# Opening of a differential-attention layer with experts: order of one weight load, of weight stores, and of the first evictions

## The chip, the cores and the metric

The kernel runs on one core of one Trainium2 chip. The metric is the device time of one execution in microseconds (us); lower is better. Everything is in float32; products are made of a high and a low part of each operand.

## The reference

The input X has 2 x 1024 tokens of 128 numbers. Each token is normalised; the normalised tokens go through an attention with 16 heads, whose weights are the difference of two softmaxes, and through a feed-forward part with one main network and two of eight experts chosen per batch. The sum with X is the output.

```python
xn = _layernorm(x, axis=-1)
# attention: H = 16 heads, D = 64
Q = einsum('bse,hec->bhsc', X, Wq) + bq ; K likewise ; V = einsum('bse,hed->bhsd', X, Wv) + bv
A1 = Q1 @ K1^T * s ; A2 = Q2 @ K2^T * s          # halves of Q and K
P = softmax(A1) - lam * softmax(A2)
O = P @ V ; Y = concat(O) @ Wo + bo ; layernorm(Y) * gamma + beta, times 0.2
# feed-forward: gate on the mean token
logits = mean(x, axis=1) @ w_gate + b_gate ; top 2 of 8 experts
out = a * main(x) + (1 - a) * sum of gate_w * expert(x)
x = x + attention(xn) + ffn(xn)
```

## The kernel before

The program has one instruction stream per engine and orders them by semaphores, all written out by hand. It has three parts: an opening (up to about 42 us), 256 steps of attention (32 pairs of batch and head, eight steps of 128 queries each), and the feed-forward part at the end. The change lies in the opening.

**Opening.** The tokens are normalised on VectorE and turned by TensorE into `xT_hi` and `xT_lo`. The queries and keys of head 0 are projected into PSUM; ScalarE takes their high parts (`q_hi`, `k_hi`), VectorE the low parts (`low_part`, lines 981 and 987, which count up `lo_done`). Then the values of all heads are made in parts: a part u is 128 tokens (u // 2) by 512 columns (eight heads), three matmuls on TensorE (line 568), 64 parts in all, 24 of them ahead of the first step (`V_EARLY`) and eight between the first steps. A part lands in one of a few PSUM banks in turn (`v_place`): u = 4 takes the bank of u = 0, u = 8 that of 4, u = 12 that of 8, u = 24 that of 20. A bank is emptied into the staging tile `pt` by VectorE, which adds the bias on the way (`evac_v`, line 1001), or, for every fourth part (u = 3, 7, 11, ...), by ScalarE without the bias (line 819), which GpSimd then adds (`bias_v`, line 503).

The staging tile holds eight groups of 128 tokens. SP stores group i = u // 2 into `v_scratch` in memory (`store_v`, line 326) when both of its parts are there; the group i + 8 may be written into its place only when that store has landed (`v_stored`).

**Weights.** For each head, SP loads the raw weights of queries and keys (`load_w`, line 303, three transfers), GpSimd splits them into high and low parts (`split_w`, lines 409 to 416), and SP stores the split parts for the second batch (`store_w`, line 308). Two heads are held at a time. In GpSimd's order the split of head 1 stands ahead of `start_y` (line 421, the copy that starts the accumulator) and of the bias adds.

**Gate.** VectorE adds up the row sums (line 1010) and forms the mean token (line 1012); TensorE multiplies it by the gate's weights (line 580) between parts 13 and 14; VectorE and ScalarE work out the two experts (lines 1016 to 1035).

**Steps.** In each step TensorE makes the scores of both softmaxes (line 597), VectorE the row maximum (line 1044), ScalarE the exponentials (line 838), VectorE the reciprocal sums, GpSimd scales and adds the two (lines 514 and 517), TensorE transposes the result (line 617), and every fourth step multiplies it by the values (line 633), which SP has loaded back from `v_scratch` (line 295).

SP's order around the change, before it:

```python
            sp.wait_ge(lo_done, 1)
            cross_q(0)
            load_w(1)
            ...
            for i in range(V_EARLY // 2):
                store_v(i)
                if i % 2 and i // 2 < NW:
                    store_w(i // 2)
                    load_w(i // 2 + 2)
```

Of the kernel before, what the change touches and what calls it, by code (L numbers as in the profile page):

```python
# [13 lines left out]
B, S, E = 2, 1024, 128  # L14
# [28 lines left out]
NW = 2  # L43
# [5 lines left out]
def build(nc, X, Wq, bq, Wk, bk, Wv, bv, Wo, bo, gamma, beta, lam,  # L49
# [5 lines left out]
    with ExitStack() as ctx:  # L55
# [3 lines left out]
        def sem(name):  # L59
            return ctx.enter_context(nc.semaphore(name))  # L60
# [82 lines left out]
        small_loaded, bias_loaded, rows_loaded = sem("small_loaded"), sem("bias_loaded"), sem("rows_loaded")  # L143
# [3 lines left out]
        xn_ready, xt_ps, xt_hi, xt_lo = sem("xn_ready"), sem("xt_ps"), sem("xt_hi"), sem("xt_lo")  # L147
# [20 lines left out]
        def after(eng, s, count):  # L168

            if not isinstance(count, int) or count > 0:  # L170
                eng.wait_ge(s, count)
# [38 lines left out]
        def by_act(u):  # L210


            return u < V_EARLY and u % 4 == 3
# [21 lines left out]
        def v_part(u):  # L235
            i, hv = divmod(u, 2)
            return v_st[:, i % TB, hv * BANK:(hv + 1) * BANK]

        def v_bank(u):
            return ps[:, v_place(u) * BANK:(v_place(u) + 1) * BANK]  # L240

        def xt_bank(i):


            bank = (6, 7, 2, 3)[i]
            return ps[:, bank * BANK:(bank + 1) * BANK]

        def raw_w(n, c0, c1):
            return wqk_raw[:, n % 2 * W_COLS + c0:n % 2 * W_COLS + c1]

        def w_of(part, n):
            return part[:, n % NW * W_COLS:(n % NW + 1) * W_COLS]
# [5 lines left out]
        def _(sp):  # L258
# [26 lines left out]
            def cross_q(par):  # L285


                cols = slice(par * S, (par + 1) * S)
                for part, crossed in ((q_hi, qx_hi), (q_lo, qx_lo)):
                    for half in range(2):  # L290
                        sp.dma_start(crossed[half * D:(half + 1) * D, cols].bitcast(F32),
                                     part[(1 - half) * D:(2 - half) * D, cols].bitcast(F32)).then_inc(q_crossed, 16)
# [7 lines left out]
            def load_w(n):  # L300
                after(sp, w_ready[n % NW], 32 * (n // NW))
                for col, src, cols in ((0, Wk, P), (P, Wk, D), (P + D, Wq, P)):
                    sp.dma_start(raw_w(n, col, col + cols), src[n, :, 0:cols]).then_inc(w_loaded[n % NW], 16)

            def store_w(n):
                sp.wait_ge(w_ready[n % NW], 32 * (n // NW + 1))
                for i, part in enumerate((wqk_hi, wqk_lo)):
                    sp.dma_start(w_scratch[2 * n + i, :, :], w_of(part, n).bitcast(F32)).then_inc(w_stored, 16)

            def reload_w(n):  # L310
                for i, part in enumerate((wqk_hi, wqk_lo)):
                    sp.dma_start(w_of(part, n).bitcast(F32), w_scratch[2 * (n - H) + i, :, :]).then_inc(w_ready[n % NW], 16)

            sp.wait_ge(lo_done, 1)
            cross_q(0)
            load_w(1)


            def store_v(i):

                for u in (2 * i, 2 * i + 1):
                    if by_act(u):
                        sp.wait_ge(v_added, u // 4 + 1)
                    else:
                        sp.wait_ge(*v_out(u))
                sp.dma_start(v_scratch[i, :, :], v_st[:, i % TB, :]).then_inc(v_stored[i % TB], 16)

            for i in range(V_EARLY // 2):
                store_v(i)
                if i % 2 and i // 2 < NW:  # L330
                    store_w(i // 2)
                    load_w(i // 2 + 2)

            for v in v_stored:
                sp.wait_ge(v, 16)
# [54 lines left out]
        def _(pool):  # L390
# [14 lines left out]
            def split_w(n):  # L405

                hi, lo = w_of(wqk_hi, n), w_of(wqk_lo, n)
                pool.wait_ge(w_loaded[n % NW], 48 * (n // NW + 1))
                pool.tensor_scalar(raw_w(n, 3 * D, W_COLS), raw_w(n, 3 * D, W_COLS), eighth, one, ALU.mult, ALU.mult)\
                    .then_inc(w_split, 1)  # L410
                after(pool, proj_mm, 2 * (n - NW) + 2)
                pool.wait_ge(w_split, 2 * n + 1)
                pool.tensor_scalar(hi, raw_w(n, 0, W_COLS), one, one, ALU.mult, ALU.mult)\
                    .then_inc(w_split, 1)
                pool.wait_ge(w_split, 2 * n + 2)
                pool.tensor_tensor(lo, raw_w(n, 0, W_COLS), hi.bitcast(F32), ALU.subtract).then_inc(w_ready[n % NW], 32)


            def start_y():
                pool.wait_ge(rows_loaded, 64)  # L420
                pool.tensor_copy(y3, gb_bc[:, 2 * E:3 * E].unsqueeze(1).to_broadcast([P, NT, E]))\
                    .then_inc(y_started, 1)
# [67 lines left out]
                .then_inc(w_ready[0], 32)  # L490
            pool.wait_ge(wv_split, 1)
            pool.tensor_tensor(wv_lo, wv_raw, wv_hi.bitcast(F32), ALU.subtract).then_inc(wv_split, 1)
            for n in range(1, NW):
                split_w(n)
            pool.wait_ge(xn_ready, 2 * B)
            start_y()

            def bias_v(first, end):
# [412 lines left out]
        def _(dve):  # L911
# [17 lines left out]
            def low_x(i):  # L929

                dve.wait_ge(xt_hi, i + 1)
                dve.tensor_tensor(xT_lo[:, i * BANK:(i + 1) * BANK], xt_bank(i),
                                  xT_hi[:, i * BANK:(i + 1) * BANK].bitcast(F32), ALU.subtract).then_inc(xt_lo, 1)
# [42 lines left out]
            def low_part(n, par, w, tile):  # L976

                dve.wait_ge(hi_done, 2 * n + 1 + w)
                if w == 0:
                    cols = slice(par * S, (par + 1) * S)  # L980
                    dve.scalar_tensor_tensor(out=q_lo[:, cols], in0=tile, scalar=bias_now[par][:, 0:1],
                                             in1=q_hi[:, cols].bitcast(F32), op0=ALU.add, op1=ALU.subtract)\
                        .then_inc(lo_done, 1)
                else:
                    for half in range(2):
                        cols = slice(par * S + half * BANK, par * S + (half + 1) * BANK)
                        lo = dve.scalar_tensor_tensor(out=k_lo[:, cols], in0=tile[:, half * BANK:(half + 1) * BANK],
                                                      scalar=bias_now[par][:, 1 + half:2 + half],
                                                      in1=k_hi[:, cols].bitcast(F32), op0=ALU.add, op1=ALU.subtract)
                    lo.then_inc(lo_done, 1)  # L990

            def evac_v(first, end):

                for u in range(first, end):
                    i, hv = divmod(u, 2)
                    if by_act(u):
                        continue
                    dve.wait_ge(v_mm, u + 1)
                    if hv == 0:
                        after(dve, v_stored[i % TB], 16 * (i // TB))  # L1000
                    dve.tensor_tensor(v_part(u), v_bank(u), bv_bc[:, hv * BANK:(hv + 1) * BANK], ALU.add)\  # L1001
                        .then_inc(v_evac, 1)


            low_part(0, 0, 0, slot[0])
            low_part(0, 0, 1, slot[2])
            low_x(2)
            low_x(3)

            dve.tensor_tensor(mean_tok, rowsum[:, 0:4:2], rowsum[:, 1:4:2], ALU.add).then_inc(route, 1)  # L1010
            dve.wait_ge(route, 1)
            dve.tensor_scalar(mean_tok, mean_tok, 1.0 / S, None, ALU.mult).then_inc(route, 1)
            dve.wait_ge(rows_loaded, 64)
            evac_v(0, 12)
            dve.wait_ge(route_mm, 1)
            dve.tensor_tensor(logit, ps[0:B, 2 * BANK:2 * BANK + NEXP], bg_bc, ALU.add).then_inc(route, 1)
            dve.wait_ge(route, 3)
# [171 lines left out]
```

## Time and profile before

| what | value |
|---|---|
| median of 3 runs | 1168.79 us (1168.78 to 1169.16) |
| profiled execution, its own time | 1167.64 us |
| its span, first to last instruction | 1165.7 us |
| granted TensorE clock, mean | 0.999 of full speed |
| busy share of the span: TensorE | 96% |
| VectorE | 78% |
| ScalarE | 82% |
| GpSimd | 84% |

The profile is of one execution; its times are counted from the start of the span. The shares are means over stages with different limits, so what the opening costs is read from the opening alone.

### The profile page before, as it was taken

The numbers are of one execution on the slowest core, as the hardware profiler recorded it, in microseconds if no ns is written. First come the engines' busy times: TensorE is split into PE (matmuls) and PEld (weight loads), VectorE is DVE, ScalarE is ACT, GpSimd is POOL, SyncE is SP. The second block draws the span as 40 slices with busy tenths as digits, with TensorE's granted clock in tenths as the row PEclk, the third lists the DMA queues.
The fourth block names the chain that finished last, engine by engine and source line by source line (L and its number), as shares of the span: only waits on it lengthen the run. The fifth ranks groups of instructions, "written<-read, shape, count | busy, mean of one in ns | idle before, by whom it ended". The sixth has DMA issues, their size and how long they took to land.

```text
span 1165.7 us, 27852 instructions
## 1 busy us (share of the span) xinstructions
PE 1121.7 (96%) x9730; PEld 775.1 (66%) x9730; DVE 903.6 (78%) x1572; ACT 955.4 (82%) x1722; POOL 977.9 (84%) x607
## 2 busy tenths in 40 slices
PE   5899999999999999999999999999999999998898
PEld 4666666666666666666666666666666666665697
DVE  7888888888888888888888888888888888875610
ACT  3598889898889988888988888888889888986432
POOL 2799999999999999999998999999898888996000
PEclk9999999999999999999999999999999999999999
DMA  8733522222221122222212211222222122100000
GB/s 202 290 87 83 126 58 50 62 62 62 62 58 38 45 62 57 56 67 56 56 45 56 53 33 38 57 56 56 56 56 57 45 56 55 28 22 1 1 19 19
DMA packets 76440, 71.28 MB, mean 61 GB/s; under 512 B 43381, under 2 KB 65397, under 8 KB 76405
## 3 DMA queue, kind: packets, MB, share of 16 engines
q1 hardware_dynamic: 75396, 70.65, 23.4%
q8 instruction: 19, 0.31, 0.1%
q10 hardware_dynamic: 880, 0.19, 0.1%
q14 instruction: 17, 0.13, 0.0%
q0 software_dynamic: 128, 0.01, 0.0%
HBM read 22.59 MB, written 14.68 MB: 32 GB/s over the span
## 4 chain that ended last, share of the span: by engine, by line
PE 67%; ACT 22%; issue 6%; DVE 3%; DMA 1%; ACTq 1%; SPq 0%; DVEq 0%
PE ps L633 21%; PE ps L597 19%; ACT work L838 12%; PE ps L617 11%; PE ps L550 9%; ACT p_mix L838 6%; PE ps L726 3%; ACT pt L860 3%; PE ps L713 2%; PE ps L568 1%; PE ps L645 1%; ACT small L792 1%; DMA v_scratch<-pt 0%; DVE pt L1001 0%; DVE p_mix L957 0%
## 5 line engine op out<-in xcount | busy, mean ns | idle before, releaser
L1044 DVE TENSOR_REDUCE small<-ps 128x1 f32<-128x1024 f32 x512 | 613.5, 1219 | 159.2 <-PE ps L597 159.2
L517 POOL TENSOR_TENSOR p_mix<-p_mix,work 128x1024 f32<-128x1024 f32 x256 | 608.9, 2378 | 21.4
L860 ACT ACTIVATE pt<-ps 128x512 f32<-128x512 f32 x512 | 306.9, 599 | 122.4 <-PE ps L617 120.4
L617 PE MATMUL ps<-ident,p_mix 64*128 64x64 f32 x4096 | 351.2, 226 | 4.1 <-issue 2.2
L514 POOL TENSOR_SCALAR work<-work,small 128x1024 f32<-128x1024 f32 x256 | 308.2, 1204 | 43.6 <-DVE small L1074 41.1
L617 PEld LDWEIGHTS ps<-ident,p_mix 64*128 64x128 f32 x4096 | 303.9, 139 | 51.9 <-issue 32.7
L838 ACT ACTIVATE p_mix<-ps,small 128x1024 f32<-128x1024 f32 x256 | 286.5, 1119 | 3.9 <-DVE small L1044 3.9
L838 ACT ACTIVATE work<-ps,small 128x1024 f32<-128x1024 f32 x256 | 285.2, 1114 | 0.2
L633 PE MATMUL ps<-pt,v_h 128*64 128x512 f32 x1024 | 248.1, 605 | 0.7 <-ACT pt L860 0.7
L597 PE MATMUL ps<-k_hi,q_hi 64*128 64x512 f32 x512 | 226.6, 443 | 4.1 <-ACT p_mix L838 3.5
L597 PE MATMUL ps<-k_hi,q_lo 64*128 64x512 f32 x512 | 224.7, 439 | 0.0
L597 PE MATMUL ps<-k_lo,q_hi 64*128 64x512 f32 x512 | 206.6, 403 | 0.0
L597 PE MATMUL ps<-k_hi,qx_hi 64*128 64x512 f32 x512 | 196.5, 460 | 1.3 <-ACT p_mix L838 1.3
L597 PEld LDWEIGHTS ps<-k_hi,q_hi 64*128 64x128 f32 x512 | 94.3, 184 | 137.4 <-ACT p_mix L838 70.6
L597 PE MATMUL ps<-k_lo,qx_hi 64*128 64x512 f32 x512 | 172.6, 397 | 0.0
L597 PE MATMUL ps<-k_hi,qx_lo 64*128 64x512 f32 x512 | 170.4, 392 | 0.0
L633 PEld LDWEIGHTS ps<-pt,v_h 128*64 128x64 f32 x1024 | 62.3, 136 | 94.2 <-issue 93.3
L597 PEld LDWEIGHTS ps<-k_hi,q_lo 64*128 64x128 f32 x512 | 94.4, 184 | 0.0
L597 PEld LDWEIGHTS ps<-k_lo,q_hi 64*128 64x128 f32 x512 | 94.0, 184 | 0.2
L597 PEld LDWEIGHTS ps<-k_lo,qx_hi 64*128 64x128 f32 x512 | 91.6, 185 | 3.0
L597 PEld LDWEIGHTS ps<-k_hi,qx_hi 64*128 64x128 f32 x512 | 81.8, 189 | 17.8 <-ACT work L838 8.1
L597 PEld LDWEIGHTS ps<-k_hi,qx_lo 64*128 64x128 f32 x512 | 92.9, 187 | 0.9
(137 smaller groups left out, 1212.8 us busy)
## 6 DMA issues: line engine op xcount, KB each, us to landing
qx_hi<-q_hi SPq DMA_DIRECT2D x64, 256.0 KB, 3.8
qx_lo<-q_lo SPq DMA_DIRECT2D x64, 256.0 KB, 4.7
v_scratch<-pt SPq DMA_DIRECT2D x16, 512.0 KB, 4.8
v_h<-v_scratch SPq DMA_DIRECT2D x32, 256.0 KB, 3.1
w_scratch<-wqk_hi SPq DMA_DIRECT2D x16, 160.0 KB, 1.8
w_scratch<-wqk_lo SPq DMA_DIRECT2D x16, 160.0 KB, 1.9
wqk_hi<-w_scratch SPq DMA_DIRECT2D x16, 160.0 KB, 2.2
wqk_lo<-w_scratch SPq DMA_DIRECT2D x16, 160.0 KB, 2.3
```

Source lines behind the costliest of these rows:

```text
L514: pool.tensor_scalar(e2, e2, l_inv[:, 2 * km + 1:2 * km + 2], l1_neg[:, km % 4:km % 4 + 1], ALU.mult, ALU.mult).then_inc(scaled, 1)
L517: pool.tensor_tensor(e1, e1, e2, ALU.add).then_inc(mix_done, 1)
L550: mm = pe.matmul(into[:, half * BANK:(half + 1) * BANK], wt[:, col:col + P], a[:, bass.ds(t0 + half * BANK, BANK)], start=j == 0, stop=j == 2)
L568: mm = pe.matmul(v_bank(u), a[:, i * P:(i + 1) * P], w[:, hv * BANK:(hv + 1) * BANK], start=j == 0, stop=j == 2)
L597: return pe.matmul(slot[SLOT[k, s]][:, half * BANK:(half + 1) * BANK], (ax if half else a)[rows, q0:q0 + P], b[rows, k0 + half * BANK:k0 + ...
L617: mm = pe.transpose(pt_ps[:, c * D:(c + 1) * D], p_mix[rows, col:col + P], ident[rows, rows])
L633: mm = pe.matmul(o_ps[half * D:(half + 1) * D, :], vh4[:, (kb // 2) % 2, c, :], pt4[:, kb % 2, c, :], start=c < 2, stop=c >= KC - 2, skip_ ...
L713: mm = pe.matmul(slot[u % 3][:, half * BANK:(half + 1) * BANK], w[set_][:, c * P:(c + 1) * P], a[:, t0:t0 + BANK], start=j == 0, stop=j == 2)
L726: mm = pe.matmul(out_ps, hidden[u % 4][:, t * P:(t + 1) * P], w24[:, 0 if f == 0 else TOPK * b + f, c, :], start=i == 0 and t % 4 == 0, st ...
L838: act.activation((p_mix, e2_buf)[s][:, k % 4 * S:(k % 4 + 1) * S], slot[SLOT[k, s]], ACT.Exp, bias=neg_max[:, m:m + 1], scale=1.0, accum_o ...
L860: act.activation(pt4[:, kb % 2, :, j * P + half * D:j * P + (half + 1) * D], pt_ps.rearrange("p (c q) -> p c q", c=KC), ACT.Copy).then_inc ...
L1044: dve.tensor_reduce(neg_max[:, m:m + 1], slot[SLOT[k, s]], AX.X, ALU.max, negate=True)\
```

## The change

Three edits, one in each of three instruction streams, and a fourth line that goes with the first.

1. SP loads head 1's weights ahead of its wait for the low queries, no longer behind the crossing of the queries. In GpSimd's stream the wait for the normalised tokens, which stood ahead of `start_y`, stands ahead of the split of head 1.
2. SP issues the stores of the weights of heads 0 and 1, and the loads of heads 2 and 3, behind all twelve early value stores, no longer behind the second and the fourth.
3. VectorE evicts the value parts 0 and 1 between the low queries and the low keys, the parts 2, 4, 5 and 6 directly behind the low keys, and only 8, 9 and 10 behind the means.

```diff
+            load_w(1)
             sp.wait_ge(lo_done, 1)
             cross_q(0)
-            load_w(1)
...
             for i in range(V_EARLY // 2):
                 store_v(i)
-                if i % 2 and i // 2 < NW:
-                    store_w(i // 2)
-                    load_w(i // 2 + 2)
+            for i in range(NW):
+                store_w(i)
+                load_w(i + 2)
...
+            pool.wait_ge(xn_ready, 2 * B)
             for n in range(1, NW):
                 split_w(n)
-            pool.wait_ge(xn_ready, 2 * B)
             start_y()
...
             low_part(0, 0, 0, slot[0])
+            dve.wait_ge(rows_loaded, 64)
+            evac_v(0, 2)
             low_part(0, 0, 1, slot[2])
+            evac_v(2, 8)
             low_x(2)
             low_x(3)
...
-            dve.wait_ge(rows_loaded, 64)
-            evac_v(0, 12)
+            evac_v(8, 12)
             dve.wait_ge(route_mm, 1)
```

VectorE's order from the normalising of the second batch (line 957) to the gate's logits, before the change; `pt<-ps,o_t` are evictions of value parts, `q_lo` and `k_lo` the low parts of head 0, `xT_lo` those of the tokens, and the two `small<-small 128x2` are the sum of the row sums and the mean.

```order
L957 TENSOR_SCALAR p_mix<-x_all,small 128x128 x8
L981 SCALAR_TENSOR_TENSOR q_lo<-ps,small,q_hi 128x1024
L987 SCALAR_TENSOR_TENSOR k_lo<-ps,small,k_hi 128x512 x2
L932 TENSOR_TENSOR xT_lo<-ps,xT_hi 128x512 x2
L1010 TENSOR_TENSOR small<-small 128x2
L1012 TENSOR_SCALAR small<-small 128x2
L1001 TENSOR_TENSOR pt<-ps,o_t 128x512 x9
L1016 TENSOR_TENSOR small<-ps,small 2x8
```

The same place of VectorE's order after the change (the lines behind 1003 are two higher or more):

```order
L957 TENSOR_SCALAR p_mix<-x_all,small 128x128 x8
L981 SCALAR_TENSOR_TENSOR q_lo<-ps,small,q_hi 128x1024
L1001 TENSOR_TENSOR pt<-ps,o_t 128x512 x2
L987 SCALAR_TENSOR_TENSOR k_lo<-ps,small,k_hi 128x512 x2
L1001 TENSOR_TENSOR pt<-ps,o_t 128x512 x4
L932 TENSOR_TENSOR xT_lo<-ps,xT_hi 128x512 x2
L1013 TENSOR_TENSOR small<-small 128x2
L1015 TENSOR_SCALAR small<-small 128x2
L1001 TENSOR_TENSOR pt<-ps,o_t 128x512 x3
L1018 TENSOR_TENSOR small<-ps,small 2x8
```

Six of the nine evictions that stood behind the mean now stand ahead of it, two of them ahead of the low keys.

SP's order from the last load of the main network to the last early value stores, before the change; `qx` are the crossed queries, `wqk_raw` the raw weights of a head, `v_scratch<-pt` the value stores and `w_scratch` the stores of split weights.

```order
L279 DMA b_bc<-in_L_ffn_b2m 128x128
L291 DMA qx_hi<-q_hi 64x1024 x2
L291 DMA qx_lo<-q_lo 64x1024 x2
L303 DMA wqk_raw<-in_L_attn_Wk 128x128
L303 DMA wqk_raw<-in_L_attn_Wk 128x64
L303 DMA wqk_raw<-in_L_attn_Wq 128x128
L326 DMA v_scratch<-pt 128x1024 x2
L308 DMA w_scratch<-wqk_hi 128x320
L308 DMA w_scratch<-wqk_lo 128x320
```

After the change the same place of SP's order reads:

```order
L279 DMA b_bc<-in_L_ffn_b2m 128x128
L303 DMA wqk_raw<-in_L_attn_Wk 128x128
L303 DMA wqk_raw<-in_L_attn_Wk 128x64
L303 DMA wqk_raw<-in_L_attn_Wq 128x128
L291 DMA qx_hi<-q_hi 64x1024 x2
L291 DMA qx_lo<-q_lo 64x1024 x2
L326 DMA v_scratch<-pt 128x1024 x12
L308 DMA w_scratch<-wqk_hi 128x320
L308 DMA w_scratch<-wqk_lo 128x320
```

The three loads of head 1 moved ahead of the crossed queries, and all twelve early value stores follow one another, with the first store of weights behind them. The order on TensorE and ScalarE is the same as before.

## Rows read from the trace of the kernel before

**Rows 1.** Busy time of each engine by stage; last: clock, DMA share, GB/s.

```profile
core 0: us, PE busy (x) PEld busy (x) DVE busy (x) ACT busy (x) POOL busy (x), PEclk, DMA share, GB/s
16.00:42.00 26.00, 22.24 (x102) 16.35 (x102) 20.64 (x50) 9.40 (x21) 10.06 (x9) 1.00 0.65 191
...
300.00:500.00 200.00, 196.76 (x1778) 133.80 (x1777) 164.84 (x282) 177.63 (x326) 190.12 (x119) 1.00 0.22 57
46.00:48.00 2.00, 2.00 (x11) 1.31 (x10) 2.00 (x5) 0.63 (x1) 0.37 (x1) 1.00 1.03 408
```

**Rows 2.** TensorE in order of time: start, us, what [idle before, releaser].

```profile
23.90 0.49 PE L568 MATMUL ps<-k_hi,xT_hi 128*128 128x512 f32 x1 [1.73 <-DVE pt L1001]
...
30.90 0.20 PE L580 MATMUL ps<-small 128*2 128x8 f32 x2
...
38.86 0.49 PE L597 MATMUL ps<-k_hi,q_hi 64*128 64x512 f32 x1
...
40.13 0.39 PE L597 MATMUL ps<-k_lo,q_hi 64*128 64x512 f32 x1
...
69.83 1.94 PE L633 MATMUL ps<-pt,v_h 128*64 128x512 f32 x8
```

**Rows 3.** VectorE in order of time, same columns.

```profile
20.36 1.40 DVE L987 SCALAR_TENSOR_TENSOR k_lo<-ps,small,k_hi 128x512 fp32r<-128x512 f32 x2
21.68 1.28 DVE L932 TENSOR_TENSOR xT_lo<-ps,xT_hi 128x512 fp32r<-128x512 f32 x2
...
23.15 3.79 DVE L1001 TENSOR_TENSOR pt<-ps,o_t 128x512 f32<-128x512 f32 x6
...
31.46 3.33 DVE L1001 TENSOR_TENSOR pt<-ps,o_t 128x512 f32<-128x512 f32 x5
36.53 0.69 DVE L1001 TENSOR_TENSOR pt<-ps,o_t 128x512 f32<-128x512 f32 x1 [1.75 <-DMA v_scratch<-pt]
...
37.32 1.19 DVE L1024 TENSOR_SCALAR small<-small 2x8 f32<-2x8 f32 x1
...
40.31 1.93 DVE L1001 TENSOR_TENSOR pt<-ps,o_t 128x512 f32<-128x512 f32 x3 [0.74 <-DMA v_scratch<-pt]
42.16 2.34 DVE L1044 TENSOR_REDUCE small<-ps 128x1 f32<-128x1024 f32 x2
44.92 1.29 DVE L1001 TENSOR_TENSOR pt<-ps,o_t 128x512 f32<-128x512 f32 x2 [0.42 <-DMA v_scratch<-pt]
```

**Rows 4.** The chain that ended last, in order of time: start, us, what.

```profile
37.37 2.85 DMA v_scratch<-pt
```

**Rows 5.** SP's queue in order of time: start and length of DMA issues.

```profile
3.00 4.73 SPq L267 DMA_DIRECT2D o_t<-in_L_attn_bv  x1
...
17.39 0.65 SPq L279 DMA_DIRECT2D b_bc<-in_L_ffn_b2m  x1
...
23.37 1.68 SPq L303 DMA_DIRECT2D wqk_raw<-in_L_attn_Wk  x2
25.09 0.46 SPq L303 DMA_DIRECT2D wqk_raw<-in_L_attn_Wq  x1
25.67 7.75 SPq L326 DMA_DIRECT2D v_scratch<-pt  x2
...
50.29 1.01 SPq L295 DMA_DIRECT2D v_h<-v_scratch  x1
```

**Rows 6.** GpSimd in order of time, same columns as rows 2.

```profile
27.74 0.45 POOL L409 TENSOR_SCALAR wqk_raw<-wqk_raw,small 128x128 f32<-128x128 f32 x1 [11.77 <-DMA wqk_raw<-in_L_attn_Wq]
...
31.73 5.04 POOL L503 TENSOR_TENSOR pt<-pt,o_t 128x512 f32<-128x512 f32 x4
37.20 1.29 POOL L503 TENSOR_TENSOR pt<-pt,o_t 128x512 f32<-128x512 f32 x1 [0.43 <-ACT pt L819]
```

**Rows 7.** VectorE beside GpSimd late in the span, in order of time.

```profile
1068.45 0.69 DVE L1064 TENSOR_TENSOR q_lo<-w_raw,q_hi 128x512 fp32r<-128x512 f32 x1 [0.24 <-ACT q_hi L849]
...
1068.32 1.73 POOL L514 TENSOR_SCALAR work<-work,small 128x1024 f32<-128x1024 f32 x1 [1.25 <-DVE small L1074]
```

**Rows 8.** Page, costliest groups: busy, mean ns of one | idle before.

```profile
L514 POOL TENSOR_SCALAR work<-work,small 128x1024 f32<-128x1024 f32 x256 | 308.2, 1204 | 43.6 <-DVE small L1074 41.1
```

## The prediction

> **What bounds the kernel now.** The first view is the table by stages [rows 1]: in the steady part TensorE is busy 196.76 of 200 us, so a step lasts as long as its matmuls and only a shorter TensorE step or an earlier start can move the end. The change touches no matmul. The question is therefore when the steady part begins. In the opening, from 16 to 42 us, TensorE is busy 22.24 of 26 us, VectorE 20.64, and each waits for something else in turns.
>
> The second view is the order of time on each engine. TensorE starts u = 4 (a value part: 128 tokens, half of the heads) at 23.90 after 1.73 us of waiting for VectorE [rows 2], because u = 4 takes the PSUM bank of u = 0, and VectorE empties u = 0 only at 23.15 [rows 3]. VectorE then waits three times for a transfer out of the staging tile: 1.75 us ahead of 36.53, 0.74 ahead of 40.31, 0.42 ahead of 44.92 [rows 3]. The third view, the chain of waits, says what was late behind 40.31: the store issued at 37.37, which landed 2.85 later [rows 4].
>
> Why 37.37? SP's own queue shows it [rows 5]. The first two value stores lie at 25.67 with 7.75 us over both: the second needs u = 3, which ScalarE copies and GpSimd finishes with the bias. GpSimd starts that work at 31.73, because it stands behind the split of head 1's weights (from 27.74, after 11.77 us of waiting for the load) and the copy into the accumulator [rows 6]; the load was issued by SP at 23.37 to 25.55 [rows 5]. After the second store SP issues the stores of head 0's weights and the loads of head 2's, and the third value store follows at 37.37. So three queues in a row make VectorE late, and the first row maximum starts at 42.16 [rows 3].
>
> **The change part by part.** I follow the opening with the new orders; all times are in the profiled execution.
>
> *Load ahead of the low queries.* SP is free at 18.04 and the low queries are ready at about 20.45 [rows 3, 5]. The three issues took 1.68 and 0.46 us, so they fit: 18.05 to about 20.2, Wq issued near 19.7. Ahead of 27.74 its landing took 2.65 from the issue at 25.09 [rows 5, 6], so it lands near 22.35, and GpSimd's run from the split to the first bias add (27.74 to 31.73, 3.99 us) starts there: the adds begin at 26.35 instead of 31.73. Four took 5.04 us, 1.26 each [rows 6]. The second store can go at 27.6 instead of 33.4. The crossed queries are issued from 20.45 as before.
>
> *Weights' stores behind the value stores.* Nothing stands between the value stores now. The third needs u = 4 and 5 only, so it goes about half a microsecond behind the second, at 28.1. When all 16 DMA engines are full they move 408 GB/s [rows 1], so 512 KB take 1.3 us; behind the second store (27.6 plus 2.85, 30.5) the third to fifth land near 31.8, 33.1 and 34.4. I cost this edit at nothing elsewhere: it puts the weights' stores, the loads of heads 2 and 3 and the load of the first values later in the queue, which now ends at 50.29 with that load; the first use of those values is at 69.83 [rows 2, 5], 19 us of cover. Without that cover each SP microsecond would cost one.
>
> *Two parts evicted sooner.* An eviction takes 3.79/6 = 0.63 us. VectorE: low queries to 20.45, u = 0 and 1 to 21.7, low keys 1.32 more to 23.05 (they now come 1.3 later; u = 6, which needs their bank, reaches TensorE at 23.2, since a part takes 7.0/10 = 0.69 with the short gap at 30.90 left out [rows 2]), u = 2, 4, 5, 6 to 25.55, the two low halves of x and the two small means (21.68 to 23.15, 1.47 [rows 3]) to 27.05. u = 4 starts at 21.9, directly behind u = 3. What is late next is u = 12: it needs the bank of u = 8, evicted only behind the means, at 27.7. TensorE would reach it at 27.35.
>
> *A price that must be added.* The mean of the tokens is a TENSOR_SCALAR of 128x2 from SBUF to SBUF. Before the change GpSimd was idle then; now it adds biases. The one such row beside GpSimd's work is 37.32: 2x8 elements take 1.19 us and end at 38.51, with the add that GpSimd began at 37.20 ending at 38.49 [rows 3, 6]. So such an instruction is held to the end of GpSimd's. Here it comes at 27.0 and the running add lasts from 26.35 to 27.6: 0.6 us. Bounds: 0 if GpSimd is between instructions or narrow ones are spared, 1.26 for a whole add; if the hold outlasts one add, the run ends with its third at 30.1, 3.1 us. I take 0.6, the nearest row. The longer bounds are rivals.
>
> A rule speaks for more. The Trainium skill, "SBUF — State Buffer", section "Who interferes with whom", says that a VectorE instruction with two SBUF inputs contends with a GpSimd instruction that reads SBUF and that whichever comes second waits until the first is done. The sum of the row sums, one instruction ahead of the mean, is of that kind. In this trace a subtraction of two SBUF tiles at 1068.45 came 0.13 after GpSimd began; it took 0.69, the time of an eviction of the same size, and GpSimd's took 1.73 instead of the 1.20 of its mean [rows 7, 8]. So the one that came first paid, and the trace disagrees for that pair. By the row the hold is 0.6; by the rule both small instructions are held, and that is the first rival below.
>
> *The sum.* u = 8 is evicted by 28.3, u = 12 starts at 28.4 instead of 23.90 + 8 x 0.685 = 29.4: **1.0 earlier**, and so is all up to the gate's matmul (30.90) and the five evictions from 31.46 [rows 2, 3]. u = 18 follows them at 33.75 instead of 36.53, since its store landed at 30.5: ready at 34.4 instead of 37.2, **2.8 earlier**. The gate's small work took from 37.14 to 39.57; without its held instruction 1.4, with one held for part of a bias add about 2.1: to 36.5 (35.8 to 36.8). u = 20 to 22 without a DMA wait (1.93 [rows 3]): to 38.4. TensorE meanwhile runs u = 14 to 23 from 30.05 without waiting: to 36.95, and the first scores 38.86 - 36.95 = 1.9 earlier. Twelve matmuls of a step's scores last from 38.86 to 40.52 [rows 2]; the first tile is whole near 1.4, at 38.35. So the first row maximum begins at 38.4 instead of 42.16: **3.75 earlier**. TensorE and VectorE arrive there within 0.1 us of each other, so a term of either alone hardly shortens it. The third wait, 0.42 ahead of 44.92, goes too (its store lands near 34.4, needed at 40.7); as the wait is on the path only until TensorE's own work takes over, I count 0.3. Together **4.0 us** (3.75 + 0.3, rounded; 4.6 with no hold at the mean). From there on each step waits for the one ahead of it, and TensorE's steady part starts and ends that much sooner.
>
> The profiled execution took 1167.64 (span 1165.7 and 1.94 around it); the median of the runs is 1168.79, 1.15 more. 1167.64 - 4.0 = 1163.6 in a profile, and **1164.8** as a median. A measurement of this kernel tells about 0.2%, 2.3 us, from no change.
>
> **The rivals.**
> - *Both small instructions are held*, the sum to 27.6 and the mean through the next add to 28.85: 1.85 instead of 0.6. TensorE's u = 12 is then 0.25 later than before, but the three DMA waits are still gone: 4.0 - 1.25 = 2.75, **1166.0**. For it: the rule; against it: the row of 1068.45.
> - *The change does only a part*: the mean is held through the whole run of adds (3.1), or the value stores land late because six of them, 3.1 MB, now fall between 27.6 and 33. 4.0 - 2.5 = 1.5, **1167.3**. For it: GpSimd's adds follow each other without a gap; the DMA engines are full from 46 to 48 [rows 1]. Against it: each landing has 2 us or more to spare.
> - *Slower: SP is held at the load.* It is in order, and an issue that finds no room lasts: that of bv took 4.73 us [rows 5]. If all three of the load did, SP would reach the crossed queries at 32.2 and the first value store at 35.1; it lands at 38.0, the second at 39.2, 2.7 later than now, and the row maximum comes at 43.9: 1.7 late, less 0.3, **1170.2**. It decides once the three issues last over about 10 us. Against it: the same three issues lasted 2.14 together at 23.37 and 25.09 [rows 5].
>
> **How the numbers follow.** Forecast (a hold up to one add) 0.61, still shorter 0.03; both held 0.18; a part 0.14; slower 0.04. The range is 1163.7 to 1167.3: it reaches from no hold at the mean with a little more (1164.2 less 0.5 for the gate's work) over the first rival to the second's value. It leaves out the slower rival, about half of the second and the tail below. Faster by over 0.2% takes in the forecast, the tail and most of the first rival, whose 2.75 lies just past the bound: 0.77; within 0.2%: 0.19; slower: 0.04.
>
> **What the profile would show.** GpSimd's split of head 1 at 22 to 23 and its first bias add near 26.4; u = 4 directly behind u = 3 on TensorE, and a new wait of about 1 us ahead of u = 12; the mean's TENSOR_SCALAR lasting 0.2 to 1.4 us; no wait of VectorE or ScalarE for a transfer out of the staging tile; the first row maximum near 38.4; the steady part unchanged at 98% TensorE. The prediction is wrong if the load lands as late as before, if the mean is held longer than one add, or if the steps after 42 us were waiting for something that does not move with the opening.

## The result, and the profile after

| | before | changed |
|---|---|---|
| median of 16 runs each | 1168.99 us | 1166.2 us |
| profiled execution, its own time | 1167.64 us | 1164.61 us |
| its span | 1165.7 us | 1162.7 us |

The ratio is 0.9975, 95% interval 0.9965 to 0.9985. Three of the 16 runs of the kernel before took 1327 to 1474 us; the ratio leaves them out, and without them its median is 1168.79. So the change is 2.6 us shorter by the medians and 2.9 by the ratio, where 4.0 were forecast. The forecast of 1164.8 is 1.4 under the median; the first rival, both small instructions of the mean held, gave 1166.0.

Times of single spans spread by several microseconds for a reason that lies late in the program (last section). The opening is therefore compared by two starts: that of the first row maximum (42.16 before, [rows 3]) and that of step 3's, the first after all early values (54.13 before). A step behind it waits for the one ahead. The low queries, which come ahead of all that an edit moves on VectorE, start between 19.17 and 19.43 in these profiles, so a difference under 0.3 between two of them says little.

VectorE after the change, in order of time (start, us, what, [idle before, releaser]):

```profile
26.58 0.58 DVE L1013 TENSOR_TENSOR small<-small 128x2 f32<-128x2 f32 x1
27.19 1.20 DVE L1015 TENSOR_SCALAR small<-small 128x2 f32<-128x2 f32 x1
...
31.19 3.98 DVE L1001 TENSOR_TENSOR pt<-ps,o_t 128x512 f32<-128x512 f32 x6
...
35.86 1.27 DVE L1031 TENSOR_TENSOR small<-small 2x1 f32<-2x1 f32 x1
37.61 1.86 DVE L1001 TENSOR_TENSOR pt<-ps,o_t 128x512 f32<-128x512 f32 x3
39.41 2.33 DVE L1046 TENSOR_REDUCE small<-ps 128x1 f32<-128x1024 f32 x2
41.67 1.27 DVE L1001 TENSOR_TENSOR pt<-ps,o_t 128x512 f32<-128x512 f32 x2
...
50.85 1.23 DVE L1046 TENSOR_REDUCE small<-ps 128x1 f32<-128x1024 f32 x1 [0.29 <-PE ps L597]
```

The three waits for a transfer out of the staging tile (1.75, 0.74 and 0.42 in [rows 3]) are gone: the evictions at 31.19, 37.61 and 41.67 have no bracket. The first row maximum starts 2.75 earlier, step 3's 3.28. Two small instructions stand out. The sum of the row sums, two numbers in each of 128 partitions, takes 0.58, and the mean behind it 1.20; about 0.16 is their time when nothing stands in the way (below).

GpSimd in the same stretch:

```profile
21.86 0.45 POOL L409 TENSOR_SCALAR wqk_raw<-wqk_raw,small 128x128 f32<-128x128 f32 x1 [5.78 <-DMA wqk_raw<-in_L_attn_Wq]
...
25.85 3.87 POOL L503 TENSOR_TENSOR pt<-pt,o_t 128x512 f32<-128x512 f32 x3
...
35.83 1.29 POOL L503 TENSOR_TENSOR pt<-pt,o_t 128x512 f32<-128x512 f32 x1 [1.43 <-ACT pt L819]
```

The split starts 5.9 earlier than in [rows 6], and three bias adds of 1.29 or less follow one another from 25.85. The first ends at 25.85 + 1.29 = 27.14. The second by itself:

```profile
27.10 1.27 POOL L503 TENSOR_TENSOR pt<-pt,o_t 128x512 f32<-128x512 f32 x1
```

It ends at 28.37. The sum (26.58 + 0.58 = 27.16) and the mean (27.19 + 1.20 = 28.39) end on VectorE at the same two moments. The 2x1 instruction at 35.86 ends with the add that began at 35.83.

TensorE where it starts u = 12, and the chain of waits from there on:

```profile
29.04 0.50 PE L568 MATMUL ps<-k_hi,xT_hi 128*128 128x512 f32 x1 [1.32 <-DVE pt L1001]
```

```profile
28.39 0.60 DVE pt L1001
...
29.04 1.66 PE ps L568 x6
...
30.83 7.01 PE ps L568 x30
37.84 1.60 PE ps L597 x12
...
44.69 1.86 PE ps L597 x10
```

Before, the chain went through VectorE, SP's queue and two landings between 31 and 45. Now it stays on TensorE from 29.04 to past 46.5, so whatever lies between the mean and u = 12 sets the opening's end.

The table by stages (columns as in [rows 1]) has the opening with TensorE busy 23.79 of 26 us (22.24 before) and the steady part as it was:

```profile
16.00:42.00 26.00, 23.79 (x112) 17.57 (x110) 24.61 (x54) 10.89 (x24) 11.49 (x11) 1.00 0.91 312
300.00:500.00 200.00, 196.76 (x1774) 133.35 (x1774) 165.18 (x283) 178.40 (x326) 190.20 (x119) 1.00 0.22 55
```

SP's queue has the early value stores in one piece, and the first load of values 3.9 earlier than in [rows 5]:

```profile
23.58 16.65 SPq L326 DMA_DIRECT2D v_scratch<-pt  x12
...
46.35 0.38 SPq L295 DMA_DIRECT2D v_h<-v_scratch  x1
```

### The profile page after: what moved, and what is told of

The parts are those of the page before. It is cut to its first block, busy times and chain, and to the rows that moved or that the text cites. A ratio compares the mean times of both kernels' runs of the same rounds, so it can differ in the third digit from the quotient of the medians.

```text
span 1162.7 us, 27852 instructions
## 1 busy us (share of the span) xinstructions
PE 1121.5 (96%) x9730; PEld 775.2 (67%) x9730; DVE 904.8 (78%) x1572; ACT 955.3 (82%) x1722; POOL 977.8 (84%) x607
## 4 chain that ended last, share of the span: by engine, by line
PE 67%; ACT 22%; issue 6%; DVE 3%; ACTq 1%; DMA 0%; DVEq 0%; SPq 0%
PE ps L633 21%; PE ps L597 19%; ACT work L838 12%; PE ps L617 11%; PE ps L550 9%; ACT p_mix L838 6%; ACT pt L860 3%; PE ps L726 3%; PE ps L713 2%; PE ps L568 1%; ACT small L792 1%; PE ps L645 0%; DVE pt L1001 0%; DMA x_all<-in_L_attn_X 0%; ACTq L792 0%
```

## The experiments

Edit 1 is the load ahead of the low queries, edit 2 the weights' stores behind the value stores, edit 3 the earlier evictions. Every ratio is to the kernel before on the same chip (medians of different rows may come from different chips); "step 3" is the start of its row maximum in the profile.

| run | ratio, 95% interval | median | step 3 |
|---|---|---|---|
| the change | 0.9975, 0.9965 to 0.9985 | 1166.2 | 50.85 |
| load_alone (1) | 0.9986, 0.9975 to 0.9997 | 1168.25 | 51.17 |
| stores_alone (2) | 0.9988, 0.9980 to 0.9997 | 1167.99 | 54.86 |
| evictions_alone (3) | 0.9991, 0.9982 to 1.0000 | 1168.44 | 53.31 |
| load_and_evictions (1, 3) | 0.9979, 0.9967 to 0.9991 | 1166.04 | 50.53 |
| stores_and_evictions (2, 3) | 0.9986, 0.9975 to 0.9996 | 1167.43 | 52.39 |
| mean_early | 0.9960, 0.9944 to 0.9976 | 1164.66 | 49.44 |
| mean_narrow | 0.9954, 0.9936 to 0.9973 | 1163.76 | 49.50 |
| mean_early_x_late | 0.9961, 0.9947 to 0.9975 | 1164.48 | 49.35 |

Drops of TensorE's clock late in the program (last section) spread the medians too, so the runs are also compared at one granted clock. At a mean of 0.999 of full speed the kernel before took 1168.0 us (medians 1168.09 of eight runs and 1167.95 of nine), evictions_alone 1167.47, stores_alone 1166.85, load_alone 1165.48 (one run), load_and_evictions 1164.73, the change 1164.52, mean_narrow 1163.29 and mean_early 1163.12 (medians of two to four runs each). Their gains, 0.5, 1.2, 2.5, 3.3, 3.5, 4.7 and 4.9, follow those at step 3 (0.82, -0.73, 2.96, 3.60, 3.28, 4.63 and 4.69) within 0.5, with stores_alone as the one exception. So what is won in the opening arrives at the end.

### load_alone

```diff
+            load_w(1)
             sp.wait_ge(lo_done, 1)
             cross_q(0)
-            load_w(1)
```

(and `pool.wait_ge(xn_ready, 2 * B)` ahead of the split, as in the change.)

> The kernel before with the first edit alone: head 1's weights are loaded ahead of the low queries (and GpSimd waits for the normalised tokens ahead of the split). Theory A, the late load is the root of the three waits for the staging tile: GpSimd's bias adds begin near 25.9 instead of 31.73, the value stores follow, VectorE's three DMA waits (1.75, 0.74, 0.42 us) vanish although the weights' stores still stand between the value stores. The mean of the tokens, at 22.9, now meets GpSimd's split and is held up to 0.9. The row maximum of step 3 begins 2.0 us earlier with that hold, 2.9 without (54.13 before, 50.85 with the whole change); the span 1.8 to 2.7 shorter. Theory B, the block of weight transfers between the value stores is the root: SP still spends about 3.9 us on each block, the third value store is still late, the waits of 0.74 and 0.42 stay, the gain is at most 1.

VectorE:

```profile
31.48 4.01 DVE L1001 TENSOR_TENSOR pt<-ps,o_t 128x512 f32<-128x512 f32 x6
...
37.94 1.86 DVE L1001 TENSOR_TENSOR pt<-ps,o_t 128x512 f32<-128x512 f32 x3
...
51.17 1.22 DVE L1044 TENSOR_REDUCE small<-ps 128x1 f32<-128x1024 f32 x1 [0.29 <-PE ps L597]
```

One edit alone takes away all three transfer waits and brings step 3 forward by 2.96 of the 3.28. The mean lies before 23.2 here, where the second instruction of GpSimd's split ends (23.00) and the third has not begun (23.14), and is not held (0.15 and 0.17 long). With the load early no wait is left, so the late load was the cause, as forecast; for the two later waits it is not the only cure, as the next run shows. The median is only 1.05 shorter, less than the 1.8 that were expected at the least: one of its twelve runs had a mean clock of 0.999, where eight of the 33 before had it.

### stores_alone

```diff
             for i in range(V_EARLY // 2):
                 store_v(i)
-                if i % 2 and i // 2 < NW:
-                    store_w(i // 2)
-                    load_w(i // 2 + 2)
+            for i in range(NW):
+                store_w(i)
+                load_w(i + 2)
```

> The kernel before with the second edit alone: the stores of weights and the loads of heads 2 and 3 behind all twelve early value stores. Theory A (the late load is the root): the second value store still waits for GpSimd's add at 33.0, so the wait of 1.75 ahead of 36.53 stays whole; only the waits of 0.74 and 0.42 go; step 3's row maximum about 1.0 us earlier, the span 0.7 to 1.0 shorter. Theory B (the block of weight transfers is the root): most of the change's 3.0 us, 2 or more.

VectorE, then the chain:

```profile
38.29 0.69 DVE L1001 TENSOR_TENSOR pt<-ps,o_t 128x512 f32<-128x512 f32 x1 [3.23 <-DMA v_scratch<-pt]
...
54.86 1.23 DVE L1044 TENSOR_REDUCE small<-ps 128x1 f32<-128x1024 f32 x1 [0.29 <-PE ps L597]
```

```profile
33.38 4.81 DMA v_scratch<-pt
```

The waits of 0.74 and 0.42 are gone, as both theories had it. The wait ahead of u = 18 grew from 1.75 to 3.23, which I had not expected: the store issued at 33.38 landed after 4.81, where the one at 37.37 in [rows 4] took 2.85. That further value stores follow it at once is not the reason by itself. In stores_and_evictions below the same stores follow at the same distances, and the second landed like this:

```profile
33.25 2.62 DMA v_scratch<-pt
```

Why this one landed late stays open. TensorE ran out of work for 1.98, and its granted clock then went down to the lower level (columns as in [rows 1]):

```profile
38.00:40.00 2.00, 0.97 (x3) 0.78 (x4) 1.68 (x3) 0.60 (x1) 1.05 (x1) 0.83 1.02 406
40.00:42.00 2.00, 2.00 (x7) 1.17 (x7) 1.86 (x11) 0.20 (x1) 0.23 (x1) 0.50 1.02 406
```

So step 3 is 0.7 later in this profile, not earlier. The median is 1.3 us shorter. The profiled execution took 1170.51, the longest of the eleven (from 1166.78 on), and at a mean clock of 0.999 three runs are 1.2 shorter than the kernel before, near the 0.7 to 1.0 of theory A. So the late landing and the drop are probably not in most executions; that is not shown, as the trace is of this one alone.

### evictions_alone

```diff
             low_part(0, 0, 0, slot[0])
+            dve.wait_ge(rows_loaded, 64)
+            evac_v(0, 2)
             low_part(0, 0, 1, slot[2])
+            evac_v(2, 8)
...
-            dve.wait_ge(rows_loaded, 64)
-            evac_v(0, 12)
+            evac_v(8, 12)
```

> The kernel before with the third edit alone: value parts 0 and 1 evicted ahead of the low keys, 2 to 6 ahead of the means. Both theories: TensorE's wait of 1.73 ahead of u = 4 goes and u = 12 starts near 27.8 instead of 29.4, since GpSimd is idle when the mean is taken and nothing holds it. Theory A: all of this is given back at the wait for the second value store, which still lands near 36.5, and the first row maximum stays at 42.2: no change in the span, within 0.3 us. Rival C, the evictions carry the gain by themselves: 1.5 us or more shorter.

VectorE:

```profile
36.03 0.69 DVE L1001 TENSOR_TENSOR pt<-ps,o_t 128x512 f32<-128x512 f32 x1 [2.93 <-DMA v_scratch<-pt]
...
53.31 1.23 DVE L1046 TENSOR_REDUCE small<-ps 128x1 f32<-128x1024 f32 x1 [0.28 <-PE ps L597]
```

The 1.73 that u = 4 had waited is gone, and VectorE waits longer ahead of u = 18: 2.93 instead of 1.75. Step 3 gains 0.8, more than the 0.3 allowed for, and the median 0.1%, with 1.0000 at the edge of the interval. Without the early load the evictions run into the same store.

### load_and_evictions and stores_and_evictions

The same edits 1 and 3 together, without 2; and 2 and 3 together, without 1.

> The whole change without its second edit: the stores of weights stay between the value stores. Theory A: with the load early no value store is late enough to be waited for (the third lands near 34, needed at 37.6; the fifth near 38, needed at 41.7), so the opening is that of the whole change: first row maximum near 39.4, step 3's near 50.9, span 1162.7 within 0.3. Theory B: the waits of 0.74 and 0.42 come back, about 1 us of the 3.0 is lost.

> The whole change without its first edit: the load of head 1's weights stays behind the crossed queries, GpSimd's order is that of before. Theory A, the late load is the root: the second value store still waits for GpSimd's add near 33.0, lands 3.1 to 4.8 later, and VectorE waits for it 2 to 5 us ahead of u = 18; step 3's row maximum no earlier than 53, the span 1 us shorter than before or less. Theory B, the load only helps where the weights' stores are in the way: 2 us or more of the 3 remain.

VectorE of the first, with 1 and 3:

```profile
26.60 0.21 DVE L1013 TENSOR_TENSOR small<-small 128x2 f32<-128x2 f32 x1
26.85 1.21 DVE L1015 TENSOR_SCALAR small<-small 128x2 f32<-128x2 f32 x1
...
50.53 1.23 DVE L1046 TENSOR_REDUCE small<-ps 128x1 f32<-128x1024 f32 x1 [0.28 <-PE ps L597]
```

and of the second, with 2 and 3:

```profile
35.97 0.69 DVE L1001 TENSOR_TENSOR pt<-ps,o_t 128x512 f32<-128x512 f32 x1 [2.90 <-DMA v_scratch<-pt]
...
52.39 1.22 DVE L1046 TENSOR_REDUCE small<-ps 128x1 f32<-128x1024 f32 x1 [0.29 <-PE ps L597]
```

Without edit 2 the kernel is as short as the whole change (1166.04 against 1166.2, step 3 even 0.32 earlier): edit 2 adds nothing that can be seen beside edit 1. GpSimd's adds began 0.34 sooner in this profile, so the sum came near the end of the first add and lasted only 0.21; the two small instructions lost 0.06 + 1.04 = 1.10 instead of 1.46, and step 3 is earlier by about that difference. Without edit 1 the wait ahead of u = 18 is back with 2.90, and half of step 3's gain is gone. Step 3 was expected there no earlier than 53 and a gain of 1 us at most; it came at 52.39, and the median is 1.4 shorter, so theory A missed by about half a microsecond. Theory B's 2 did not come either.

### mean_early

The whole change, with the two small instructions of the mean moved between the evictions of u = 0 and u = 1, where GpSimd is still idle:

```diff
-            evac_v(0, 2)
+            evac_v(0, 1)
+            dve.wait_ge(xt_hi, 4)
+            dve.tensor_tensor(mean_tok, rowsum[:, 0:4:2], rowsum[:, 1:4:2], ALU.add).then_inc(route, 1)
+            dve.wait_ge(route, 1)
+            dve.tensor_scalar(mean_tok, mean_tok, 1.0 / S, None, ALU.mult).then_inc(route, 1)
+            evac_v(1, 2)
```

> The changed kernel with one move: the sum of the row sums and the mean are taken between the evictions of parts 0 and 1, near 21.1, while GpSimd is idle (it begins at 21.86). Theory A, these two small instructions are held by GpSimd's bias adds and the hold delays u = 12 and all of TensorE's work behind it: both last 0.15 to 0.17 there, u = 12 starts near 27.8 instead of 29.04, step 3's row maximum near 49.6 instead of 50.85, the span 1.2 us shorter than with the change (1161.5 against 1162.7 at a full clock). Rival D, VectorE or ScalarE takes over as the bound once TensorE is earlier (the first row maximum came 0.06 ahead of the end of VectorE's evictions): less than 0.5 of the 1.2 arrives.

VectorE:

```profile
21.10 0.15 DVE L1009 TENSOR_TENSOR small<-small 128x2 f32<-128x2 f32 x1
21.29 0.17 DVE L1011 TENSOR_SCALAR small<-small 128x2 f32<-128x2 f32 x1
...
49.44 1.23 DVE L1048 TENSOR_REDUCE small<-ps 128x1 f32<-128x1024 f32 x1 [0.28 <-PE ps L597]
```

Both take 0.32 together instead of 1.78, and step 3 comes 1.41 sooner than in the change: the whole hold of 1.46 had gone through to TensorE. Head 1's weights landed late in this execution, and the split began at 24.33 instead of 21.86; no transfer wait came back. The next two runs, with the split at 21.98 and 21.97, have the same step 3, so that is not what was won.

### mean_narrow

The whole change, with the mean left in its place, but written as one instruction per batch on one number per partition, the second number coming in as the instruction's scalar:

```diff
-            dve.tensor_tensor(mean_tok, rowsum[:, 0:4:2], rowsum[:, 1:4:2], ALU.add).then_inc(route, 1)
-            dve.wait_ge(route, 1)
-            dve.tensor_scalar(mean_tok, mean_tok, 1.0 / S, None, ALU.mult).then_inc(route, 1)
+            for b in range(B):
+                dve.tensor_scalar(mean_tok[:, b:b + 1], rowsum[:, 2 * b:2 * b + 1], rowsum[:, 2 * b + 1:2 * b + 2],
+                                  1.0 / S, ALU.add, ALU.mult).then_inc(route, 1)
```

> The changed kernel with the mean made in place, between the low halves of x and the eviction of u = 8, by two TENSOR_SCALAR instructions of 128x1 (one SBUF tensor and a pointer scalar each) instead of a TENSOR_TENSOR and a TENSOR_SCALAR of 128x2. GpSimd is adding biases at that time as before. Theory A1, what is held is an instruction that reads two SBUF tensors or two columns at once: each lasts 0.13 to 0.2, u = 12 starts near 27.8, step 3's row maximum near 49.6, the span 1.2 us shorter than with the change. Theory A2, any VectorE instruction that reads SBUF alone is held: they last as long as before the edit (1.2 or more together) and the times stay those of the change, 29.0 and 50.9.

VectorE, then GpSimd:

```profile
26.71 0.33 DVE L1014 TENSOR_SCALAR small<-small 128x1 f32<-128x1 f32 x2
...
49.50 1.23 DVE L1046 TENSOR_REDUCE small<-ps 128x1 f32<-128x1024 f32 x1 [0.28 <-PE ps L597]
```

```profile
25.98 3.90 POOL L503 TENSOR_TENSOR pt<-pt,o_t 128x512 f32<-128x512 f32 x3
```

At the same place, in the middle of GpSimd's first add, these two take 0.33 together. So it is the form of the instruction that was held, not the place alone. The steps of the changed kernel show the same, VectorE first and GpSimd below:

```profile
47.64 0.14 DVE L1075 RECIPROCAL small<-small 128x2 f32<-128x2 f32 x1
47.71 0.18 DVE L1076 TENSOR_SCALAR small<-small 128x1 f32<-128x1 f32 x1
```

```profile
45.63 2.39 POOL L517 TENSOR_TENSOR p_mix<-p_mix,work 128x1024 f32<-128x1024 f32 x1
```

Of these two kinds 136 and 108 began 0.2 us or more into an instruction of GpSimd with over 0.3 us of it left, and none was held. What was held, here and below, is TENSOR_TENSOR with two inputs in SBUF, even of one column (2x1 at 35.86), and TENSOR_SCALAR of two columns or eight.

This is the shortest kernel of all, 0.9954 of the one before; its interval overlaps that of the change, but step 3 is 1.35 earlier.

### mean_early_x_late

mean_early, with the two low halves of x (`low_x`) moved behind all of the first evictions as well, so that u = 12's bank is free sooner; TensorE gets a wait for them ahead of the gate's matmul.

```diff
-            low_x(2)
-            low_x(3)
             evac_v(8, 12)
+            low_x(2)
+            low_x(3)
```

> The changed kernel with the mean early, as in the run mean_early, and the two low halves of x of the second batch behind the evictions of parts 8, 9 and 10 (TensorE's gate matmul then waits for these halves too). Theory A: u = 12 finds its bank free and starts near 27.4, the wait ahead of it is gone, TensorE runs from u = 2 to the steps without a wait; step 3's row maximum near 49.2, the span 1.6 us shorter than with the change, near 1161. Rival D: VectorE's gate work and the hold at its TENSOR_TENSOR of 2x1 end the row maxima later, and no more than mean_early gives arrives.

Step 3 starts at 49.35, 0.09 sooner than in mean_early, which is within what the profiles differ by; 0.4 was expected. With the hold gone there was nothing left to win ahead of u = 12: TensorE does not wait there in mean_early either.

### port_probe

The change, with one small VectorE instruction behind the second row maximum of every step, on a constant tile that nothing waits for: a sum with two SBUF inputs in even steps, a product with one in odd steps. Over 256 steps they meet GpSimd's instructions at all distances.

```diff
+                    if k % 2:
+                        dve.tensor_scalar(small[:, 218:220], ident[:, 0:2], 2.0, None, ALU.mult)
+                    else:
+                        dve.tensor_tensor(small[:, 220:222], ident[:, 0:2], ident[:, 2:4], ALU.add)
```

> The changed kernel with one small instruction of VectorE added behind the second row maximum of every step, reading a constant tile in SBUF: in even steps a TENSOR_TENSOR of 128x2 with two SBUF inputs, in odd steps a TENSOR_SCALAR of 128x2; the outputs are used by nothing. GpSimd runs TENSOR_SCALAR (1.20 us) and TENSOR_TENSOR (2.38 us) of 1024 columns in turns. Theory A, each is held to the end of the GpSimd instruction that runs when it comes, whichever that is: durations spread from 0.15 to 2.4 us, long ones end with GpSimd's. Theory E, only some pairs hold (the subtraction of two SBUF tiles late in the span took its usual time beside GpSimd's TENSOR_SCALAR, and GpSimd's was longer): TENSOR_TENSOR rows beside GpSimd's TENSOR_SCALAR stay at 0.15.

The page's groups, then three of the pairs, VectorE first and GpSimd below (all from the order of time):

```profile
L1098 DVE TENSOR_TENSOR small<-ident 128x2 f32<-128x2 f32 x128 | 63.2, 493 | 0.0
L1096 DVE TENSOR_SCALAR small<-ident 128x2 f32<-128x2 f32 x128 | 61.1, 477 | 0.0
```

```profile
81.77 1.19 DVE L1098 TENSOR_TENSOR small<-ident 128x2 f32<-128x2 f32 x1
87.74 0.38 DVE L1096 TENSOR_SCALAR small<-ident 128x2 f32<-128x2 f32 x1
94.78 0.16 DVE L1096 TENSOR_SCALAR small<-ident 128x2 f32<-128x2 f32 x1
```

```profile
80.54 2.39 POOL L517 TENSOR_TENSOR p_mix<-p_mix,work 128x1024 f32<-128x1024 f32 x1
86.89 1.20 POOL L514 TENSOR_SCALAR work<-work,small 128x1024 f32<-128x1024 f32 x1
94.66 1.20 POOL L514 TENSOR_SCALAR work<-work,small 128x1024 f32<-128x1024 f32 x1
```

The first two end with GpSimd's instruction: 81.77 + 1.19 = 82.96 against 82.93, and 88.12 against 88.09. The same holds for all 129 such instructions that began 0.2 us or more into one of GpSimd with over 0.15 us of it left; they lasted its rest and 0.00 to 0.04 more. The kind made no difference. The third began 0.12 into a TENSOR_SCALAR of GpSimd and was not held. Of 31 that came within the first 0.16 us of such an instruction, 30 passed (0.15 to 0.19 us), and one at 0.155 was held; from 0.17 on all were held. Beside GpSimd's TENSOR_TENSOR the three earliest, 0.03, 0.10 and 0.11 into it, were held. At 493 and 477 ns a piece instead of 0.16 us, the span of this one execution is 15 us longer; its clock also dropped in the opening, so not all of that need be the hold.

## Why the prediction was right or wrong, point by point

- **The early load: right.** The split of head 1 was forecast near 22.35 and came at 21.86, the adds at 26.35 and came at 25.85. The load was enough to remove all three transfer waits (load_alone), as the reading of three queues in a row had it. A rough landing time, 2.65 from one row, served well; that it was so near is in part luck, since the split of mean_early began at 24.33 with the same order.
- **The earlier evictions: right.** u = 4 directly behind u = 3, and a new wait ahead of u = 12: forecast 1.0, measured 1.32.
- **The hold at the mean: the step that failed.** I sized it at 0.6, one held instruction, and it measured 0.43 + 1.03 = 1.46: both were held, one behind the other, each to the end of the add that ran. This is the first rival's mechanism, priced at 1.85 and 1166.0, and given 0.18. u = 12 was to start at 28.4 and started at 29.04. TensorE then came to the scores at 37.84 instead of 36.95, the 0.64 from the hold and 0.25 from its own matmuls between; the first tile of scores took 1.57 instead of 1.4. Together 1.0 of the 3.75 at the first row maximum: 2.75 was measured. mean_early gives the price of the hold by taking it away: 1.41 at step 3. That the median lies 0.2 from the rival's 1166.0 is partly luck: the hold was 0.4 less than the rival priced, and TensorE's own work 0.4 more than I had.
- **Why it failed: the reading of [rows 7].** There a VectorE instruction began 0.13 after GpSimd's, by the stamps, and GpSimd's was the one that lasted longer. I took it for a pair in which two SBUF inputs are not held. In port_probe 30 of 31 small instructions that began in the first 0.16 us of a TENSOR_SCALAR of GpSimd were not held, and 0.13 falls in that time. So VectorE probably was first there; that is argued from the small instructions, as no larger one was moved against GpSimd's. The rule of the Trainium skill, "SBUF — State Buffer", section "Who interferes with whom", by which whichever comes first keeps the other waiting until it is done, agrees with the probe (129 of 129) and with the mean in the change, and it fits [rows 7], where GpSimd's instruction lasted 0.53 longer than its mean. One row with a start difference of 0.13 us was too little to set against it. The prediction also overlooked a row. It calls 37.32 the only such row beside GpSimd's work, but the trace of the kernel before has another, a TENSOR_SCALAR of 128x8 beside GpSimd's subtraction, VectorE first and GpSimd below:

```profile
14.79 1.20 DVE L948 TENSOR_SCALAR small<-small 128x8 f32<-128x8 f32 x1
13.60 2.37 POOL L492 TENSOR_TENSOR k_lo<-w_raw,k_hi 128x1024 fp32r<-128x1024 f32 x1 [3.77 <-ACT k_hi L782]
```

  It ends at 15.99 with GpSimd's at 15.97, where the same instruction took 0.17 at 6.70, so a hold of 1.0 us could be read there too.
- **The gate's small work: mis-sized a little.** I had 2.1 and it took 2.5 (35.09 to 37.61). Another instruction than the one I named was held, the 2x1 at 35.86 (1.27). It cost nothing: in the chain TensorE runs through, and the first tile of scores is whole at 39.4, when VectorE comes to it.
- **The stores of weights moved at no cost: right, and no use either.** The cover held, as the load of the first values came at 46.35. But I counted on their absence between the value stores for a part of the gain, and load_and_evictions is as short with them there. The landings that I had put at 30.5, 31.8, 33.1 and 34.4 came near 29.8, 31.2, 32.4 and 33.8 in the change, 1.3 apart as forecast. That they do so is not certain: in stores_alone one took 4.81, and in the change a later one, issued at 32.54, took 5.8, for which nothing waited.
- **The size at the end.** The span is 3.0 shorter and the median 2.6, of 3.28 at step 3; at a clock of 0.999 the gain is 3.1 against the profiled execution before (1167.64) and 3.5 against the runs of the experiments. The third wait, counted at 0.3, brought 3.28 - 2.75 = 0.53. TensorE and VectorE were to arrive at the first row maximum within 0.1 us of each other, and did. In the chain it is TensorE, and mean_early, which moves both, shows the hold going through in full.

## What to carry to other kernels

When a change starts one engine's work earlier, look at what small work of another engine it will now lie beside: two instructions of 0.16 us took back 1.4 us of a possible 4.7 at step 3. Here such an instruction was cheap beside GpSimd when it read one number per partition and its second operand as the scalar (0.33 for both), or when it was moved to where GpSimd idles (0.32). A stall that three queues in a row caused was cured at the first of them. Edit 2 then added nothing that could be seen; edit 3 brought step 3 forward by 0.3 with the hold, and by 1.7 once the hold was gone (51.17 to 49.44).

## What the runs showed of the hardware that was not expected

**A small instruction lasts as long as the large one that holds it.** 2 elements in each of 128 partitions cost 1.20 us beside GpSimd's adds, and in the probe the whole rest of GpSimd's instruction, within 0.04 us. Where GpSimd's adds followed each other without a gap, the waiting one still got in at the boundary: the second add ended at 28.37, the mean at 28.39, and the third add began at 28.44. It held nothing, and the second rival's 3.1 did not come.

**The clock drops after short waits of TensorE, not always.** All eleven profiles show a drop to the lower level (1.2 GHz, half of full speed) or near it some 105 to 110 us before the end, behind a wait of 1.72 to 1.75 us for ScalarE; here, in the changed kernel, TensorE's wait, and the stretch behind it (columns as in [rows 1]):

```profile
1056.57 0.50 PE L597 MATMUL ps<-k_hi,q_hi 64*128 64x512 f32 x1 [1.73 <-ACT p_mix L838]
```

```profile
1058.00:1062.00 4.00, 4.00 (x24) 2.21 (x21) 2.45 (x2) 1.79 (x4) 3.92 (x3) 0.64 0.00 0
```

Some 16 to 18 us ahead of it lies a like wait (1.74 ahead of 1040.63 in the changed kernel); six of the eleven profiles drop behind that one too, and the others, the change among them, stay at 1.00. In load_alone and stores_and_evictions a further drop follows some 20 us later, behind a wait of 1.72, which in the others leaves the clock at 1.00. In load_alone:

```profile
1082.00:1084.00 2.00, 2.00 (x8) 0.47 (x4) 0.00 (x0) 1.33 (x2) 0.00 (x0) 0.50 0.00 0
```

Its span is 1167.4 at a mean clock of 0.993, though its step 3 came 2.96 earlier than before. That is why no span is compared here by itself. A lower clock lengthens the matmuls in it (0.63 us instead of 0.39 for one of 512 columns in stores_alone's opening), but what decides whether the other drops come is open.
